# Output projection from split halves, and the row update moved to the first half of the next group

## The edit

The high half of `ygT` and of `wo` is now written by ScalarE's copy in type f32r, and VectorE subtracts it from the full value to get the low half (`gated_lo` for the rows, once for each tile; `output_weights_lo` for the weights, once). The halves lie in the space of buffers that the feed-forward layers use. The projection makes three products of halves for each of the four pieces of 128. Bank 2 is free when `gated_lo` has read it, and the output product waits for it. In VectorE's list the row update and its sums (`residual`) move from behind the gate of the first tile to ahead of the first convolution; the steps of `norm` all come ahead of the second `scan_in`, and `chains` now makes two steps of `sizes` in place of two of each.

```diff
--- before.py
+++ after.py
@@ -161,6 +161,9 @@
         coef = part("ffn", 2, BT)
         coefs = part("ffn", 2, 2, BT, split=True)
         gus = part("ffn", 2, 2, BT, split=True)
+        assert EC * BT == 2 * CC * DM and CC * P == BT
+        wos = coefs.rearrange("p a b t -> p (a b t)").rearrange("p (w c d) -> p w c d", w=2, c=CC)
+        ygs = gus[:, :, 1, :].rearrange("p w (c t) -> p w c t", t=P)
 
 
         diagD = sb("diagD", [P, CC, P])
@@ -241,8 +244,8 @@
             "pool": ("outer", "gul", "col")}
         ATT_SEMS = {
             "pe": ("hps", "pps", "dtps", "cums", "zps", "zaps", "xps", "cbps", "segps", "ydps", "offps", "stps", "ytps", "ops"),
-            "act": ("h", "back", "u", "xc", "eu", "decays", "lx", "tz", "xt", "bt", "ss", "yt", "o", "zc"),
-            "dve": ("xn", "conv", "raw", "ab", "a", "cbm", "m", "yoff", "yadd", "state", "yg", "x1", "hl"),
+            "act": ("h", "back", "u", "xc", "eu", "decays", "lx", "tz", "xt", "bt", "ss", "yt", "o", "zc", "woh"),
+            "dve": ("xn", "conv", "raw", "ab", "a", "cbm", "m", "yoff", "yadd", "state", "yg", "x1", "hl", "yl", "wol"),
             "pool": ("ad", "xdt", "xdd", "dec")}
         ffn_s = [{n: sem(f"f{L}_{n}") for names in FFN_SEMS.values() for n in names} for L in range(2)]
         att_s = {n: sem(f"a_{n}") for names in ATT_SEMS.values() for n in names}
@@ -844,6 +847,17 @@
                 v.tensor_tensor(hb(y1[:, g, :]), hb(bank[4][:, :]), per_head(decays[:, q, 0, g, :]), ALU.mult)\
                     .then_inc(S["yoff"], 1)
 
+            def gated_lo(k):
+
+                dve.wait_ge(S["yt"], nth(k))
+                v.tensor_tensor(ygs[:, LO, :, :].rearrange("p c t -> p (c t)"), bank[2][:, :],
+                                ygs[:, HI, :, :].rearrange("p c t -> p (c t)").bitcast(fp32), ALU.subtract).then_inc(S["yl"], 1)
+
+            def output_weights_lo():
+
+                dve.wait_ge(S["woh"], nth(1))
+                v.tensor_tensor(wos[:, LO, :, :], wo[:, :, :], wos[:, HI, :, :].bitcast(fp32), ALU.subtract).then_inc(S["wol"], 1)
+
             def state_of(k):
                 dve.wait_ge(S["dec"], nth(k))
                 dve.wait_ge(S["stps"], nth(k))
@@ -897,9 +911,8 @@
                 sizes = Steps(softplus, SOFTPLUS, f, r) if front else Steps(factor, FACTOR, "even")
 
                 def chains():
-                    for _ in range(2):
-                        sizes()
-                        norm()
+                    sizes()
+                    sizes()
 
                 if not prev:
                     ch.wait()
@@ -926,23 +939,23 @@
                     state_of(k)
                     sums_of(TILES - GT, GT, ffn_s[0]["out"])
                     ch.wait()
-                norm()
+                while norm.n < norm.count:
+                    norm()
                 scan_in(k + 1)
+                if prev:
+                    ch.wait(norm.last)
+                    residual(b - 1)
                 if front:
                     conv(f, r, 0, chains)
                 weights_of(k + 1, 1)
-                norm()
                 gated(k, q, 0)
-                norm()
-                while norm.n < norm.count:
-                    chains()
-                if prev:
-                    ch.wait(norm.last)
-                    residual(b - 1, sizes)
+                if not prev:
+                    output_weights_lo()
                 sizes()
                 from_before(k + 1, b, q, 1)
                 sizes()
                 state_of(k + 1)
+                gated_lo(k)
                 if front:
                     conv(f, r, 1, chains)
                     while sizes.n < sizes.count:
@@ -954,6 +967,7 @@
                 if front:
                     conv(f, r, 3)
                     conv(f, r, 4)
+                gated_lo(k + 1)
                 while sizes.n < sizes.count:
                     sizes()
 
@@ -1196,7 +1210,7 @@
             def gated_t(k):
                 act.wait_ge(S["ytps"], nth(k))
                 act.wait_ge(S["ss"], nth(k))
-                s.activation(ygT[:, :, :].rearrange("p c t -> p (c t)"), bank[2][:, :], ACT.Copy).then_inc(S["yt"], 1)
+                s.activation(ygs[:, HI, :, :].rearrange("p c t -> p (c t)"), bank[2][:, :], ACT.Copy).then_inc(S["yt"], 1)
 
             def output(k, b, g):
                 act.wait_ge(S["ops"], nth(k))
@@ -1244,6 +1258,10 @@
                     gate(b, q, 1)
                 else:
                     first_gate(k + 1, 1)
+                    act.wait_ge(ffn_s[0]["ecol"], nth(BLOCKS * EC))
+                    act.wait_ge(prep, PREPARED + 1)
+                    s.activation(wos[:, HI, :, :].rearrange("p c d -> p (c d)"), wo[:, :, :].rearrange("p c d -> p (c d)"), ACT.Copy)\
+                        .then_inc(S["woh"], 1)
                 if front:
                     gate_copy_b(f, r, 0)
                     gate(f, r, 0)
@@ -1711,7 +1729,7 @@
                 if g:
                     pe.wait_ge(S["xt"], nth(k - 1))
                 else:
-                    pe.wait_ge(S["yt"], nth(k - 2))
+                    pe.wait_ge(S["yl"], nth(k - 1))
                 transposes([(cols(bank[2], c), cols(xc[q][:, c, :], g)) for c in range(CC)]).then_inc(S["xps"], 1)
                 pe.wait_ge(S["bt"], nth(k - 1))
                 mm(bank[7][:, 0:P], [(cols(BTt[q], g), cols(CTt[q], g))])
@@ -1745,13 +1763,15 @@
             def gated_t(k, g):
                 pe.wait_ge(S["yg"], nth(k))
                 pe.wait_ge(S["xt"], nth(k + 1 - g))
-                pe.wait_ge(S["yt"], nth(k - 1))
+                pe.wait_ge(S["yl"], nth(k - 1))
                 transposes([(cols(bank[2], c), cols(y1[:, g, :], c)) for c in range(CC)]).then_inc(S["ytps"], 1)
 
             def output(k):
-                pe.wait_ge(S["yt"], nth(k))
+                pe.wait_ge(S["wol"], nth(1))
+                pe.wait_ge(S["yl"], nth(k))
                 pe.wait_ge(S["o"], nth(k - 1))
-                mm(bank[3][:, 0:DM], [(ygT[:, c, :], wo[:, c, :]) for c in range(CC)]).then_inc(S["ops"], 1)
+                mm(bank[3][:, 0:DM], [p for c in range(CC) for p in split3(
+                    lambda w: ygs[:, w, c, :], lambda w: wos[:, w, c, :])]).then_inc(S["ops"], 1)
 
             def group(b, q, front, prev):
                 k, f, r = b * AG + 1, b + 1, 1 - q
```

## The computation

```python
zxbcdt = u @ W_in.T
...
xBC = silu(conv)                      # 4 taps
...
dt = softplus(dt + dt_bias)
A = -exp(A_log)
y = ssd_scan(x * dt[..., None], A * dt, B_ssm, C_ssm, block_len=CHUNK)
y = y + D_param[:, None] * x
y = y.reshape(B, L, D_INNER)          # 512 wide
y = rmsnorm_grouped(y * silu(z), norm_w, NGROUPS)
return y @ W_out.T                    # 512 -> 256, the output projection
...
x = x + attn(layernorm(x))            # the row update
```

## Baseline

| what | value |
|---|---|
| median of 3 runs | 690.45 us |
| the profiled execution | 690.26 us, span 688.5 us |
| PE busy | 632.9 us (92%) |
| PEld busy | 530.4 us (77%) |
| DVE busy | 511.7 us (74%) |
| ACT busy | 319.6 us (46%) |
| POOL busy | 306.8 us (45%) |
| chain that ended last | PE 59%, DVE 27%, issue 8%, ACT 2% |

### Profiler output for the unedited kernel

One profiled execution on the slowest core, in us unless ns is written; L12 is line 12 of the kernel. 1 busy time (PEld: TensorE's weight loads), 2 busy tenths in 40 slices (PEclk: granted clock), 3 DMA queues, 4 the chain that ended last, 5 costly groups with the idle time before them and its releaser, 6 DMA issues.

```text
span 688.5 us, 11429 instructions
## 1 busy us (share of the span) xinstructions
PE 632.9 (92%) x3756; PEld 530.4 (77%) x3756; DVE 511.7 (74%) x1430; ACT 319.6 (46%) x577; POOL 306.8 (45%) x240
## 2 busy tenths in 40 slices
PE   0998899999997998999999999986988999999997
PEld 0777788988986976677686776845877889889887
DVE  3999877779896439687786877869799586586652
ACT  3653523524534436665466655653554435335322
POOL 1488674556624444333433344340153643644542
PEclk9999999999998999999999999999999999999999
DMA  9200200000000000000000000000000000000000
GB/s 337 90 2 1 69 2 1 1 1 1 1 0 1 1 1 0 1 1 2 0 0 0 0 0 0 0 1 0 1 1 1 0 31 0 30 0 0 30 1 31
DMA packets 6968, 11.12 MB, mean 16 GB/s; under 512 B 1040, under 2 KB 5904, under 8 KB 6544
## 3 DMA queue, kind: packets, MB, share of 16 engines
q1 hardware_dynamic: 6928, 10.63, 4.4%
HBM read 8.53 MB, written 2.10 MB: 15 GB/s over the span
## 4 chain that ended last, share of the span: by engine, by line
PE 59%; DVE 27%; issue 8%; ACT 2%; POOL 1%; SPq 1%; DVEq 0%; POOLq 0%; ACTq 0%
PE bank L1440 38%; PE bank L1585 16%; DVE work L813 5%; PE bank L1446 4%; DVE x L885 2%; DVE work L492 1%; DVE equal L586 1%; DVE work L610 1%; DVE work L855 1%; DVE equal L594 1%; DVE workr L720 1%; DVE work L598 1%; DVE work L588 1%; DVE equal L583 1%; DVE stats L503 1%
## 5 line engine op out<-in xcount | busy, mean ns | idle before, releaser
L1300 POOL TENSOR_TENSOR workr<-work,workr 128x512 fp32r<-128x512 f32 x64 | 102.3, 1599 | 163.4 <-ACT workr L995 163.3
L1585 PEld LDWEIGHTS bank<-wd,workr 128*128 128x128 f32 x768 | 102.6, 195 | 5.0
L1585 PE MATMUL bank<-wd,workr 128*128 128x256 f32 x768 | 104.6, 287 | 0.0
L1440 PE MATMUL bank<-workr,wg 128*128 128x512 f32 (+1 forms) x384 | 101.0, 398 | 1.1 <-DVE work L610 0.8
L1440 PE MATMUL bank<-workr,wu 128*128 128x512 f32 (+1 forms) x384 | 98.3, 391 | 0.0
L995 ACT ACTIVATE workr<-work 128x512 fp32r<-128x512 f32 x64 | 40.4, 630 | 105.1 <-PE bank L1585 61.5
L1446 PE MATMUL bank<-cst,work 128*128 128x128 f32 (+1 forms) x368 | 57.6, 281 | 32.2 <-DVE work L492 18.4
L1440 PEld LDWEIGHTS bank<-workr,wu 128*128 128x128 f32 x384 | 72.8, 190 | 15.6
L610 DVE SCALAR_TENSOR_TENSOR work<-work,bank 128x512 f32<-128x512 f32 x64 | 43.7, 683 | 52.0 <-PE bank L1440 23.1
L1446 PEld LDWEIGHTS bank<-cst,work 128*128 128x128 f32 (+1 forms) x368 | 43.2, 146 | 47.9 <-issue 30.6
L1440 PEld LDWEIGHTS bank<-workr,wg 128*128 128x128 f32 x384 | 69.1, 191 | 13.3 <-DVE work L610 1.2
(11 more groups left out here) (151 smaller groups left out, 1145.8 us busy)
## 6 DMA issues: line engine op xcount, KB each, us to landing
x<-in_u SPq DMA_DIRECT2D x4, 512.0 KB, 6.6
out<-x SPq DMA_DIRECT2D x3, 512.0 KB, 3.0
work<-in_wg SPq DMA_DIRECT2D x1, 1024.0 KB, 5.6
staged<-in_wu SPq DMA_DIRECT2D x1, 1024.0 KB, 7.7
staged<-in_wd SPq DMA_DIRECT2D x1, 1024.0 KB, 12.5
work<-in_win SPq DMA_DIRECT2D x1, 640.0 KB, 3.6
work<-in_de SPq DMA_DIRECT2D x1, 512.0 KB, 11.0
work<-in_ue SPq DMA_DIRECT2D x1, 512.0 KB, 11.7
```

The costliest lines, as they stand in the source:

```text
L1300: gp.tensor_tensor(gus[:, LO, n % 2, :], gu[:, n % 2, :], gus[:, HI, n % 2, :].bitcast(fp32), ALU.subtract)\
L1440: last = nc.tensor.matmul(out, lhsT, rhs, start=n == 0, stop=n == len(pairs) - 1)
L1585: last = nc.tensor.matmul(o, lhsT, rhs, start=u % NU == 0 and m == 0 and g % 2 == 0, stop=u == NU - 1 and m == 2, skip_group_check=True)
```

## Timing with the edit

Change in run time: +3.9%.

The changed kernel takes 717.93 us (median of 4 runs, 716.72 to 719.28) against 689.91 us of the kernel before (4 runs, 688.75 to 692.9): a ratio of 1.0389, with a 95% interval of 1.0357 to 1.0421. The forecast was 698 us, with 688.5 to 704: the direction came, the size did not.

The account below looks back on a forecast made before the run. TensorE was taken to bind early in each scan group and VectorE from the second convolution on; +1.15 to +1.75 us for six groups (+7 to +10 us) plus about +1 us for the weights gave 698 us, range 688.5 to 704.

Parts of the forecast that it names:

- Where the limit lies: Loop group of 29.00 us: TensorE binds up to 355.44, then VectorE (8.15 of 8.54 us) until the next group's transposes.
- The projection gets 0.25 us shorter for each product: Output product on TensorE, 1.95 to 1.68 us; only the one early in a group counts: -0.25 us.
- The low half's subtraction stands ahead of the second convolution, and a second one ends the group: Two VectorE subtractions per group: first waits for ScalarE's copy, +0.7 us; second delays the next transposes, about +0.3 us.
- softplus steps: VectorE in a loop group: two more softplus steps land behind ScalarE's copy, +0.4 us.
- The moved row update costs 0 to 0.6 us for a group: Row update with sums (2.5 us) goes ahead of the first convolution, mostly paid back: 0 to +0.6 us.
- The sum: +1.15 to +1.75 us for each of six loop groups, +7 to +10 us, plus about +1 us for splitting weights.
- pay-back: First convolution: taking the norm steps out of it pays back most of the row update's 2.5 us.
- What the update leaves is not given back: Stretch behind the update's old place: it doesn't shrink, as the copy sets its end.
- The first group costs +1 us, for the split of the weights: Splitting the weights, done once outside the loop's per-group terms: about +1 us.
- gap of 1.7 us: VectorE ahead of the first convolution in a loop group: norm steps fill an idle gap of 1.71 us.
- The end was put at nothing: From the last group on: the prediction's sum has no term for this part.
- The rival named: First convolution over 2 us earlier without norm steps, each group 1 us shorter: 685.5 us; faster by over 0.5%: 0.22.

## Review

### Why the prediction was wrong

The prediction said slower, 698 us within 688.5 to 704; the kernel took 717.9 us against 689.9, a ratio of 1.039. What it said point by point:

**Where the limit lies.** It said that in a group of the loop TensorE binds first and VectorE from the second convolution on. That held for the kernel before, and for the first and the last stretch of the changed one, where VectorE is busy 8.58 of 9.04 us. It did not hold in the middle stretch: there TensorE, busy throughout before, was busy 11.44 of 12.54 us and waited 1.10 us for VectorE's gate.

**The projection gets 0.25 us shorter for each product.** Twelve products of halves took 1.67 us where four in full float32 took 1.95, and the first stretch of a group shrank by 0.22 us. Right.

**The low half's subtraction stands ahead of the second convolution, and a second one ends the group: +0.7 and +0.3 us, with +0.4 us of softplus steps behind the copy.** Each subtraction took 0.69 us. With the split alone, in the old order, a group grew from 28.99 to 29.58 us, 0.6 us, against 0.75 us by these terms without the softplus steps; the softplus steps measured 0.43 us. Right, a little high.

**The moved row update costs 0 to 0.6 us for a group.** This is the step that failed in the loop, and the main cause of the outcome that the runs isolate: the early update cost 9.9 us in the six groups, 1.6 us each (31.17 against 29.58 us), about a third of the 28 us lost. With the update alone put back behind the gate (and a softplus step behind each of its instructions, as before), the kernel took 704.4 instead of 717.9 us, and the loop 177.64 instead of 187.55 us. The rest of that gap is not the update's, as it lies in stretches where both kernels do the same: 2.6 us ahead of the scan stage and 2.2 us in the first group, where the mean granted clock over 12 us was 0.57 against 0.75.

The sum took the update at 2.5 us with its sums, as it stood behind the gate, where only its first instruction ran beside a GpSimd product. In the new place the pair starts together with GpSimd's product of rows and step size and runs through the next one:

```profile
358.81 1.04 POOL L1418 TENSOR_TENSOR work<-work 128x512 f32<-128x512 f32 x1 [3.45 <-ACT work L1205]
358.81 2.58 DVE L899 SCALAR_TENSOR_TENSOR x<-work,varc,x 128x256 f32<-128x256 f32 x2
...
360.07 1.04 POOL L1422 TENSOR_TENSOR work<-work 128x512 f32<-128x512 f32 x1 [0.22 <-POOL work L1418]
```

With these two GpSimd products cut to an eighth (seven of eight heads left out) and everything else in place, the pair took 1.08 instead of 2.58 us and the kernel 709.3 instead of 717.9 us. A group then took 30.00 us, 0.40 us above the 29.60 us of the kernel with short products and the late update. So 1.2 of the 1.6 us are the GpSimd products. The prediction's pay-back was there once GpSimd was out of the way: the product behind the first convolution, in which the norm steps no longer stand, began 4.15 us behind the mask product, against 4.27 us in the kernel before and 5.65 us in the changed kernel. The other 0.4 us fit the softplus steps that the move pushes behind the copy (0.43 us in the traces); no run took these alone. The Trainium skill, "GPSIMD Engine Reference", section "1. Specifications", says that GpSimd shares its interfaces to SBUF, the on-chip working memory, with VectorE and contends with instructions that have two SBUF inputs. The update has two (the projected row and `x`), and the trace agrees, 2.58 against 1.08 us. The row that warned stood in the profile before: of the update's two instructions, the one beside a GpSimd product took 1.27 us and the one without 0.47 us, and GpSimd's timeline showed two products right behind the gap that the update moved to:

```profile
344.92 1.04 POOL L1400 TENSOR_TENSOR work<-work 128x512 f32<-128x512 f32 x1 [3.22 <-ACT work L1191]
...
346.18 1.04 POOL L1404 TENSOR_TENSOR work<-work 128x512 f32<-128x512 f32 x1 [0.22 <-POOL work L1400]
...
351.07 1.42 POOL L1410 TENSOR_TENSOR state<-state,work 64x512 f32<-64x512 f32 x1 [3.85 <-PE bank L1440]
...
351.51 1.27 DVE L885 SCALAR_TENSOR_TENSOR x<-work,varc,x 128x256 f32<-128x256 f32 x1
...
352.78 0.47 DVE L885 SCALAR_TENSOR_TENSOR x<-work,varc,x 128x256 f32<-128x256 f32 x1
```

**What the update leaves is not given back.** The prediction said that the stretch behind the gate would not shrink, as the copy sets its end. That was right, and it is why the two parts of the change are worse together: with the new order but no split, the equally slow update (2.58 us) cost 0.50 us for a group, as the second convolution came 2.06 us behind the gate instead of 3.85 us. With the split the second convolution waits for transposes, copy and subtraction, 4.23 us behind the gate, and a later gate is no longer made up for.

**The first group costs +1 us, for the split of the weights.** It cost 9.1 us (41.86 against 32.73 us), and this is the largest part of the miss. The prediction looked at the loop only. In the first group the norm steps are those of a layer norm over eight columns, and there is no gap of 1.7 us there to fill. They held the mask product, which came 17.79 instead of 14.43 us behind the first one: 3.4 us. TensorE idled 5.28 us, then ran at a clock of 0.54 for 9.3 us. With the old placing of these steps in that group alone, the mask product came at 14.39 us, and the kernel took 712.6 us, 5.3 us less.

The other 5.8 us lie behind that mask product (24.07 against 18.30 us). With the new order of VectorE's list but no split, at the same mean clock of 0.57 over the first 12 us, that part took 22.30 us. An estimate from these is 4.0 us for the lower clock and 1.8 us for the split, with that of the weights in it (1.05 us on ScalarE, 1.23 us on VectorE). The lower clock came in this place in all seven profiled kernels other than the one before, also behind an idle time of 1.9 us, while the one profiled execution of the kernel before kept 1.00 behind an equal idle time. Other executions of the kernel before took from 688.7 us at a mean granted clock of 0.989 to 693.05 us at 0.982, so its clock varies too. Whether the change causes the fall is open.

**The end was put at nothing.** From the last group on the changed kernel lost 4.4 us, for which the sum had no term. In the last group the second mask product came 9.35 instead of 6.86 us behind the first, again with all norm steps ahead of it, and the last projection waited 1.87 us for its low half instead of 0.79 us for the copy. The split in the old order lost 5.6 us there and the new order without the split 2.2 us; a clock of 0.57 over the first 8 us in the first of the two, and over the first 4 us in the changed kernel (1.00 before), makes them no clean measure. How much of the 4.4 us is the clock and how much the order is open.

**The sum.** Six groups at +1.15 to +1.75 us should give 7 to 10 us; they gave 14.0. The first group gave 9.1 for 1, and the end 4.4 for 0. With 0.2 us ahead of them that is the 27.7 us of the profiled span, 18 us beyond the middle of the sum: 8.1 us of these in the first group, 5.3 us in the loop, 4.4 us at the end.

**The rival named.** A first convolution that comes 2 us earlier without the norm steps did not appear: it began 3.6 us behind the mask product instead of 1.5, and 1.5 us again with the update put back. With the update put back and the norm steps left early, a group took the same 29.58 us as with both in the old place, so nothing was to be had from there.

### What to carry to other kernels

A gap on VectorE is only free for work that doesn't meet GpSimd's: before an instruction, above all one with two SBUF inputs, is moved, look up what GpSimd does at the new place and take the duration from a row beside such work. A change to a program list that several groups share has to be costed in the first and the last group too, where the same steps are other ones and the gap may be missing. And where one part of a change ties a stretch to a copy, time that another part adds ahead of that stretch is no longer given back: cost the two together. When one part is put back and the time falls, look at which stretches it fell in: of 14.2 us here, 4.8 us lay where the two kernels were the same.

### What the runs showed of the hardware

The update of 128x256 values took 0.44 us with GpSimd idle (two in 0.87 us in the last group), about 1.3 us each in the pair beside two GpSimd products of 1.04 us, and 1.08 us for the pair beside products of 0.29 us. In both, the pair ended 0.28 us behind the end of the second product. The two long GpSimd products at that place took 1.04 us each in both cases, with and without the update beside them. Even a step on two columns was held, 0.89 instead of 0.16 us, when it fell beside a GpSimd product in the last group:

```profile
482.01 0.16 DVE L449 TENSOR_TENSOR rs<-rs 128x2 f32<-128x2 f32 x1
482.04 1.05 POOL L1418 TENSOR_TENSOR work<-work 128x512 f32<-128x512 f32 x1 [1.37 <-ACT work L1205]
482.21 0.89 DVE L450 SCALAR_TENSOR_TENSOR rs<-rs 128x2 f32<-128x2 f32 x1
```

A step with one tensor input was held as well: it took 1.01 instead of 0.16 us and ended with the GpSimd product, in the same group:

```profile
476.76 1.67 POOL L1418 TENSOR_TENSOR work<-work 128x512 f32<-128x512 f32 x1 [4.41 <-ACT work L1205]
477.44 1.01 DVE L440 TENSOR_SCALAR rs<-varc 128x2 f32<-128x2 f32 x1
```
